# Normalisation statistics, loads, fills and the split of the expert weights inside the steps of the three stages, with three group rings

### Which function is being tuned?

```python
x = x + attn(layernorm(x), Wqkv, Wo, bo)            # 16 heads of 8, rotary, causal
x = x + xattn(layernorm(x), ctx, ...)               # 77 context tokens; a small MLP on the
                                                    # score statistics sets each head's temperature
x = x + ffn(layernorm(x), ...)                      # 8 experts, top 2, low-rank deltas on a shared FFN
# layernorm: (x - mean) / sqrt(var + 1e-5), no weights
```

### What was edited?

The three `inverse_std` blocks and `split_ffn` are gone. The chain of the statistics (`variance` and `inverse` on VectorE, `root` on ScalarE) runs seven times on parts of the 64 sequences: in front of self attention for 4 sequences, then inside its first steps for the next 12 and the last 48, in its last steps for the first 48 of the second normalisation, and in the same manner at the two other seams. X arrives in five parts, the first of 4 sequences; the constants of self attention follow in three sets, each with its own wait, and the constants of the later stages are issued inside the self attention steps. Twelve steps of self attention are unrolled ahead of its loop in place of four. The first context rows of cross attention are loaded at the end of self attention. The fills of `VA` and `mT` in cross attention are done slot by slot. To make room, the raw expert weights are loaded into the tiles `E1` and `E2` once cross attention is through with them, and split in its last steps; the rings of groups there go from 4 to 3 (slots from 16 to 12), and the ring of `VA` from 12 to 11.

```diff
-def inverse_std(nc, tag, X, ST, MEAN, RSTD, with_stats, load_more=None):
-
-
-    ctx = ExitStack()
-    with ctx:
-        ve = ctx.enter_context(nc.sbuf_tensor(tag + "_ve", [128, B], F32))
-        root = ctx.enter_context(nc.sbuf_tensor(tag + "_root", [128, B], F32))
-        y = ctx.enter_context(nc.sbuf_tensor(tag + "_y", [128, B], F32))
-        t = ctx.enter_context(nc.sbuf_tensor(tag + "_t", [128, B], F32))
-        loaded = [ctx.enter_context(nc.semaphore(f"{tag}_loaded{g}")) for g in range(4)]
-        gathered = ctx.enter_context(nc.semaphore(tag + "_gathered"))
-        step = ctx.enter_context(nc.semaphore(tag + "_step"))
-        rooted = ctx.enter_context(nc.semaphore(tag + "_rooted"))
-        block = ctx.enter_context(nc.Block())
-        if with_stats is not None:
-            @block.sync
-            def _(sp):
-                for g in range(4):
-                    sp.dma_start(X[:, g * 16 * C:(g + 1) * 16 * C].rearrange("t (b c) -> t b c", c=C),
-                                 with_stats[g * 16:(g + 1) * 16].rearrange("b t c -> t b c")).then_inc(loaded[g], 16)
-                load_more(sp)
-
-        @block.scalar
-        def _(act):
-            act.wait_ge(step, 3)
-            nc.scalar.activation(root[:], ve[:], ACT.Sqrt).then_inc(rooted, 1)
-
-        @block.vector
-        def _(dve):
-            if with_stats is not None:
-                for g in range(4):
-                    dve.wait_ge(loaded[g], 16)
-
-                    for b in range(16 * g, 16 * g + 16):
-                        row_stats(nc, X, ST, b).then_inc(gathered, 1)
-                dve.wait_ge(gathered, B)
-            s6 = ST[:].rearrange("t (b six) -> t b six", six=6)
-            mean_even, m2_even, mean_odd, m2_odd = s6[:, :, 1], s6[:, :, 2], s6[:, :, 4], s6[:, :, 5]
-            nc.vector.tensor_tensor(MEAN[:], mean_even, mean_odd, ALU.add)
-            nc.vector.tensor_tensor(t[:], mean_even, mean_odd, ALU.subtract)
-            nc.vector.tensor_tensor(ve[:], m2_even, m2_odd, ALU.add).then_inc(step, 1)
-            dve.wait_ge(step, 1)
-            nc.vector.tensor_scalar(MEAN[:], MEAN[:], 0.5, None, ALU.mult)
-            nc.vector.tensor_tensor(t[:], t[:], t[:], ALU.mult)
-            nc.vector.tensor_scalar(ve[:], ve[:], 1.0 / C, EPS, ALU.mult, ALU.add).then_inc(step, 1)
-            dve.wait_ge(step, 2)
-            nc.vector.scalar_tensor_tensor(ve[:], t[:], 0.25, ve[:], ALU.mult, ALU.add).then_inc(step, 1)
-            dve.wait_ge(rooted, 1)
-            nc.vector.reciprocal(y[:], root[:]).then_inc(step, 1)
-            dve.wait_ge(step, 4)
-            nc.vector.tensor_tensor(t[:], y[:], y[:], ALU.mult).then_inc(step, 1)
-            dve.wait_ge(step, 5)
-            nc.vector.tensor_tensor(t[:], t[:], ve[:], ALU.mult).then_inc(step, 1)
-            dve.wait_ge(step, 6)
-            nc.vector.tensor_scalar(t[:], t[:], -0.5, 1.5, ALU.mult, ALU.add).then_inc(step, 1)
-            dve.wait_ge(step, 7)
-            nc.vector.tensor_tensor(RSTD[:], t[:], y[:], ALU.mult).then_inc(step, 1)
-            dve.wait_ge(step, 8)
...
+LN_STEPS = 8
+
+
+class Moments:
+
+
+    def __init__(self, nc, ctx, ST, MEAN, RSTD):
+        self.nc, self.ST, self.MEAN, self.RSTD = nc, ST, MEAN, RSTD
+        self.ve = ctx.enter_context(nc.sbuf_tensor("ln_ve", [128, B], F32))
+        self.t = ctx.enter_context(nc.sbuf_tensor("ln_t", [128, B], F32))
+        self.step = ctx.enter_context(nc.semaphore("ln_step"))
+        self.rooted = ctx.enter_context(nc.semaphore("ln_rooted"))
+
+    def variance(self, dve, chain, first, last):
+
+        nc, at, n = self.nc, LN_STEPS * chain, last - first
+        s6 = self.ST[:, 6 * first:6 * last].rearrange("t (b six) -> t b six", six=6)
+        mean_even, m2_even, mean_odd, m2_odd = s6[:, :, 1], s6[:, :, 2], s6[:, :, 4], s6[:, :, 5]
+        mean, t, ve = self.MEAN[:, first:last], self.t[:, 0:n], self.ve[:, 0:n]
+        nc.vector.tensor_tensor(mean, mean_even, mean_odd, ALU.add)
+        nc.vector.tensor_tensor(t, mean_even, mean_odd, ALU.subtract)
+        nc.vector.tensor_tensor(ve, m2_even, m2_odd, ALU.add).then_inc(self.step, 1)
+        dve.wait_ge(self.step, at + 1)
+        nc.vector.tensor_scalar(mean, mean, 0.5, None, ALU.mult)
+        nc.vector.tensor_tensor(t, t, t, ALU.mult)
+        nc.vector.tensor_scalar(ve, ve, 1.0 / C, EPS, ALU.mult, ALU.add).then_inc(self.step, 1)
+        dve.wait_ge(self.step, at + 2)
+        nc.vector.scalar_tensor_tensor(ve, t, 0.25, ve, ALU.mult, ALU.add).then_inc(self.step, 1)
+
+    def root(self, act, chain, first, last):
+
+        n = last - first
+        act.wait_ge(self.step, LN_STEPS * chain + 3)
+        self.nc.scalar.activation(self.t[:, 0:n], self.ve[:, 0:n], ACT.Sqrt).then_inc(self.rooted, 1)
+
+    def inverse(self, dve, chain, first, last):
+
+        nc, at, n = self.nc, LN_STEPS * chain, last - first
+        y, t, ve = self.RSTD[:, first:last], self.t[:, 0:n], self.ve[:, 0:n]
+        dve.wait_ge(self.rooted, chain + 1)
+        nc.vector.reciprocal(y, t).then_inc(self.step, 1)
+        dve.wait_ge(self.step, at + 4)
+        nc.vector.tensor_tensor(t, y, y, ALU.mult).then_inc(self.step, 1)
+        dve.wait_ge(self.step, at + 5)
+        nc.vector.tensor_tensor(t, t, ve, ALU.mult).then_inc(self.step, 1)
+        dve.wait_ge(self.step, at + 6)
+        nc.vector.tensor_scalar(t, t, -0.5, 1.5, ALU.mult, ALU.add).then_inc(self.step, 1)
+        dve.wait_ge(self.step, at + 7)
+        nc.vector.tensor_tensor(y, t, y, ALU.mult).then_inc(self.step, 1)
+        dve.wait_ge(self.step, at + 8)
...
+        START = 12
+        FIRST_LOADS = ("ident", "wqkv")
+        ROPE_LOADS = ("cos", "sin")
+        OTHER_LOADS = tuple(n for n in SELF_CONSTANTS if n not in FIRST_LOADS + ROPE_LOADS)
+        CHUNKS = ((0, 4), (4, 16), (16, 32), (32, 48), (48, 64))
...
-            for n in range(-4, 4):
+            for n in range(-4, START):
                 step(n, n % RING, n // RING)
-            with eng.Fori(1, B // RING - 1) as i:
+            with eng.Fori(START // RING, B // RING - 1) as i:
...
+            load_x(0)
+            for name in FIRST_LOADS:
+                load(name, first_loaded)
+            for name in ROPE_LOADS:
+                load(name, rope_loaded)
+            load_x(1)
+            for name in OTHER_LOADS:
+                load(name, others_loaded)
+            for c in range(2, len(CHUNKS)):
+                load_x(c)
+            for b in range(2):
+                sp.wait_ge(shift_set, b + 1)
+                rows(b, b)
+                load_later(sp, b)
+            for b in range(2, 8):
+                rows(b, b % 2)
+                load_later(sp, b)
+            with sp.Fori(4, B // 2) as i:
                 for p in range(2):
                     rows(2 * i + p, p)
+            load_context(sp)
...
+            def fill_shift(p):
+                act.wait_ge(others_loaded, ALL_OTHERS)
+                nc.scalar.copy(shift[:, p], future[:].unsqueeze(1).to_broadcast([128, H, T])).then_inc(shift_set, 1)
+
+            ln.root(act, 0, 0, 4)
...
+                if n == -3:
+                    fill_shift(0)
+                    nc.scalar.copy(pick_row[:], identm[:]).then_inc(pick_set, 1)
+                if n == -2:
+                    ln.root(act, 1, 4, 16)
+                    fill_shift(1)
+                if n == START - 2:
+                    ln.root(act, 2, 16, B)
+                if n == B - 1:
+                    ln.root(act, 3, 0, 48)
...
+            gather(0, 0, 4)
+            dve.wait_ge(gathered, 4)
+            ln.variance(dve, 0, 0, 4)
+            ln.inverse(dve, 0, 0, 4)
...
+                if n == -3:
+                    gather(1, 4, 16)
+                    dve.wait_ge(gathered, 16)
+                    ln.variance(dve, 1, 4, 16)
+                if n == -1:
+                    ln.inverse(dve, 1, 4, 16)
+                if 0 <= n <= START - 3:
+                    first, last = 16 + 48 * n // (START - 2), 16 + 48 * (n + 1) // (START - 2)
+                    for c in range(2, 5):
+                        lo, hi = max(first, CHUNKS[c][0]), min(last, CHUNKS[c][1])
+                        if lo < hi:
+                            gather(c, lo, hi)
+                if n == START - 3:
+                    dve.wait_ge(gathered, B)
+                    ln.variance(dve, 2, 16, B)
+                if n == START - 1:
+                    ln.inverse(dve, 2, 16, B)
+                if n == B - 1:
+                    dve.wait_ge(rows_done, 48)
+                    ln.variance(dve, 3, 0, 48)
+                if n == B:
+                    ln.inverse(dve, 3, 0, 48)
...
-            pe.wait_ge(const_set, SPLIT)
+            pe.wait_ge(first_loaded, 32)
...
-    RINGS = 4
+    RINGS = 3
     SLOTS = RINGS * GROUP
     ROUNDS = B // GROUP
     LAG = GROUP + 3
     W = JH * TC
     PART = 265
-    VRING = 12
+    VRING = 11
     QRING = 4
     R8 = float(DK) ** 0.5
     HIDDEN = slice(3 * T, 3 * T + GROUP * H)
```

(192 more changed lines are left out.)

68 lines of the change are left out of this document (31 added, 37 removed).

### What does the profiler show before the change?

How to read it: one execution, slowest core, us unless ns; L and a number is a source line. 1 busy time by engine, 2 the same in 40 slices (tenths; PEclk the granted TensorE clock), 3 DMA queues, 4 the chain that set the end, 5 groups by cost and what they waited for, 6 DMA issues and landing times. The chain is left out here.

```text
span 1770.1 us, 42709 instructions
## 1 busy us (share of the span) xinstructions
PE 1641.4 (93%) x14274; PEld 1231.9 (70%) x14336; DVE 1232.2 (70%) x2839; ACT 924.0 (52%) x2183; POOL 880.6 (50%) x977
## 2 busy tenths in 40 slices
PE   0899999999977899999999999995999999999998
PEld 0455555555545666666666666555999999999998
DVE  4577777777755667776767767615787887887876
ACT  1345455445443566665666666644545555454453
POOL 0444444444426676776776767621343343443442
PEclk9999999999996899998999989987999999999999
DMA  6000000000000000000000000000000000000000
GB/s 170 2 2 1 1 1 1 1 1 1 1 7 6 4 7 6 7 7 6 7 7 6 7 6 7 2 2 1 8 8 7 9 6 9 9 6 9 9 6 13
DMA packets 26456, 16.60 MB, mean 9 GB/s; under 512 B 6194, under 2 KB 23667, under 8 KB 26355
## 3 DMA queue, kind: packets, MB, share of 16 engines
q1 hardware_dynamic: 26354, 15.29, 3.1%
HBM read 10.03 MB, written 4.19 MB: 8 GB/s over the span
## 5 line engine op out<-in xcount | busy, mean ns | idle before, releaser
L293 ACT ACTIVATE sa_P<-sa_SK 128x1024 f32<-128x1024 f32 x128 | 131.4, 1027 | 150.8 <-PE sa_SK L438 150.8
L1458 POOL TENSOR_TENSOR ff_zz<-ff_zt 128x256 f32<-128x256 f32 x32 | 38.4, 1199 | 319.4 <-DVE ff_zt L1655 319.4
L250 POOL TENSOR_TENSOR sa_KM<-sa_HQK,sc_headmask 128x512 fp32r<-128x512 f32 x64 | 66.6, 1041 | 245.7 <-ACT sa_HQK L288 245.7
L865 ACT ACTIVATE xa_P<-xa_SK 77x1024 f32<-77x1024 f32 x128 | 130.1, 1017 | 98.0 <-PE xa_SK L1157 97.7
L1526 ACT ACTIVATE ff_SG<-bank 128x512 f32<-128x512 f32 x128 | 76.8, 600 | 192.5 <-PE bank L1728 192.5
L1645 DVE TENSOR_TENSOR ff_GL<-ff_GU,ff_GH 128x512 fp32r<-128x512 f32 x128 | 147.7, 1173 | 27.4 <-ACT ff_GH L1531 27.1
L366 DVE TENSOR_REDUCE sa_mx<-sa_SQ 128x8 f32<-128x1024 f32 x128 | 156.6, 1223 | 11.1 <-PE sa_SQ L438 8.3
L1793 PE MATMUL bank<-fh_r,ff_GH 128*128 128x256 f32 x512 | 148.2, 290 | 0.0
L1726 PE MATMUL bank<-ff_ZH,fh_b 128*128 128x256 f32 x512 | 147.8, 289 | 0.0
L791 POOL TENSOR_TENSOR xa_QMH<-xa_QBH,xc_headmask 128x512 fp32r<-128x512 f32 x64 | 72.8, 1138 | 148.2 <-ACT xa_QBH L855 148.1
L1727 PE MATMUL bank<-ff_ZL,fh_b 128*128 128x256 f32 x512 | 145.1, 283 | 0.0
(11 more groups left out here) (259 smaller groups left out, 5381.2 us busy)
## 6 DMA issues: line engine op xcount, KB each, us to landing
xa_shift<-xa_row SPq DMA_DIRECT2D x256, 2.0 KB
out<-X SPq DMA_DIRECT2D x64, 64.0 KB, 1.5
xa_cx<-ctx SPq DMA_DIRECT2D x64, 38.5 KB
sa_shift<-sa_mT SPq DMA_DIRECT2D x64, 8.0 KB, 1.8
fr_b<-L_ffn_B SPq DMA_DIRECT2D x2, 256.0 KB, 3.9
fr_r<-down_a SPq DMA_DIRECT2D x1, 512.0 KB, 4.7
fr_w<-L_ffn_w_gate SPq DMA_DIRECT2D x1, 256.0 KB, 3.5
fr_w<-L_ffn_w_up SPq DMA_DIRECT2D x1, 256.0 KB, 3.6
```

Source lines behind the costliest of these rows:

```text
L293: nc.scalar.activation(P[:, 2 * (k % 2) + h, :], SK[:], ACT.Exp).then_inc(p_ready, 1)
L865: nc.scalar.activation(P[0:TC, (2 * b + h) % 4, :], SK[0:TC, :], ACT.Exp).then_inc(p_ready, 1)
```

### How fast was the old version?

| | before |
|---|---|
| median of 3 runs, us | 1767.89 (1767.62 to 1772.02) |
| profiled execution, its own time, us | 1771.94 |
| span of the profiled execution, us | 1770.1 |
| PE busy | 1641.4 us, 93% |
| DVE busy | 1232.2 us, 70% |
| ACT busy | 924.0 us, 52% |
| POOL busy | 880.6 us, 50% |

### Did it help?

The kernel now needs 2.3% less time.

| | before | after |
|---|---|---|
| median, us | 1768.88 (4 runs, 1767.62 to 1772.02) | 1728.77 (4 runs, 1724.94 to 1729.52) |
| ratio, 95% interval | | 0.977 (0.975 to 0.979) |
| profiled execution, its own time, us | 1771.94 | 1729.46 |
| span of the profiled execution, us | 1770.1 | 1727.7 |
| PE busy, us | 1641.4 | 1639.9 |

The account below looks back on a forecast made before the run. TensorE, busy 93% of the span, sets the pace inside the stages but stands still before self attention and at two seams: 1768 - 22 - 3 - 7 = 1736 us, taken to 1734 for the clock; 1722 to 1747 holds it 8 times in 10.

Parts of the forecast that it names:

- the start: Before self attention: first transpose from 40.8 to near 11 us, freeing 30 us, of which a net 22 us stay.
- The wait for the first 4 sequences: Before self attention: with 4 sequences loaded first, about 4 us for their data, an estimate from 16 landing at 7.5.
- The chain: Before self attention, between four statistics and the first normalised tile: at most 4.3 us, the gap of the middle seam.
- The first normalised tile: Before self attention, ahead of the first transpose: 1.9 us for this tile.
- The return in the ramp: First steps of self attention: fills (3.7 us), 12 statistics (2.4 us) and another chain bring back about 7 us.
- The other 48 statistics: Self attention steps where TensorE sets the pace: 9.6 us of VectorE work, counted as 1 us.
- The middle seam: Between self and cross attention: the chain leaves a 4.3 us gap, two chains return elsewhere, fills save a little; net -3 us.
- The clock after this seam: After the middle seam: shorter gaps could keep TensorE's granted clock up, so the forecast went from 1736 to 1734 us.
- The last seam: Between cross attention and FFN: of 10.0 us about 0.9 of entry stays and 2 come back; net -7 us.
- The rival, slower steps in cross attention: Three rings for four: 0.6 us slot wait in each of 64 steps, 38 us return, near 1774; slower by over 0.3%: 0.03.

### Why was the prediction right, and what it mis-sized?

The prediction was 1734 us with a range of 1722 to 1747; measured were 1728.77 us, 40.1 us less than before, where 34 were forecast. The mechanism it named, a start and two seams in which TensorE stands still, is the cause; it missed what a chain costs inside a steady step, and the clock did not do what it took off 2 us for.

**Main cause: the start.** The forecast was that the first transpose moves from 40.8 to about 11 us and that 22 us of this stay. It moved to 7.2 us, and 26.9 us were left at the end of steady self attention (23.3 to 25.7 us in three other kernels with the same self attention). With the old start put back alone the kernel took 1754.4 us, about 25 us more than the changed kernel by the ratios (0.991 against 0.977 of the kernel before), so the start is some 25 of the 40 us. Its size was under-estimated, and part by part:

- The wait for the first 4 sequences was priced at 4 us and was 3.65.
- The chain was priced at the whole 4.3 us of the old middle seam. On 4 sequences it took 2.2 us, from the end of the statistics at 4.52 us to the first normalised tile at 6.70 (its operations take 0.15 to 0.20 us there); the seam had held a block's entry and a chain on 64 sequences.
- The first normalised tile was priced at 1.9 us and took 0.35. The 1.90 us was no property of the operation: it ran beside GpSimd's fill of `VA` (1.86 us from 30.55 us in the kernel with the old start, the tile 1.90 us from 30.59). In the changed kernel the fill starts at 0.74 us and is over.
- The return in the ramp, where fills and 12 statistics now stand, was priced at 7 us and was 4.0: the first transpose came 33.6 us earlier and the first row of maxima (the piece of each step that goes through a small copy) 29.6 us earlier.
- The other 48 statistics, inside the steady steps, were priced at 1 us and cost nothing: steps of 7.0 to 7.1 us with them, 7.0 to 7.3 in the kernel before.

**What the prediction did not price: the chain in the middle of the stage.** It named the statistics there, not the chain behind them that turns the last 48 of them into mean and inverse deviation, and this cost 3.4 us: steps of 9.0, 8.2 and 7.8 us in place of 7.1 to 7.2. Two of VectorE's operations took 0.97 and 1.08 us where 0.24 is their time beside an idle GpSimd, and the low parts that TensorE needs came late: it waited 1.60 us for them. With a plain copy in place of that chain's square root only the middle step fell, to 7.1 us: 1.1 us belong to ScalarE's table loads, 2.3 to 2.6 to VectorE. In three other kernels with the same self attention the middle step took 9.6 to 9.7 us, with the granted clock at half for its first 3.3 us or so, and the chain cost 4.8 to 5.0 us. That a VectorE operation with two inputs in SBUF contends with a GpSimd operation that reads SBUF is what the Trainium skill says ("SBUF — State Buffer", section "Who interferes with whom"), and the trace agrees: both operations end within 0.1 us of GpSimd's. Each table load took 1.28 us, and the next operation started within 0.03 us of its end. The Trainium skill has about 1283 ns for the load and about 1380 ns of drain with it ("ScalarE: Activation LUTs", section "What ACT_TABLE_LOAD costs"); the load agrees, and of the drain this trace shows nothing.

**The middle seam, -3 us, was right.** From the last maxima row of self attention to the first transpose of cross attention the changed kernel gains another 3.0 us: 1.7 us are lost in the last steps, where a root and an inverse now stand, and 4.7 us are gained behind them.

**The clock after this seam, for which the prediction took off 2 us, did not change.** In the kernel before the mean granted clock is 0.59 from 521 to 531 us, 0.50 from 531 to 561 and 0.73 from 561 to 566. Counted as full clock (2.4 GHz) or half (1.2 GHz), that is half clock from about 523 to 564 us. The windows before, and after the change (columns: window, us, busy time of PE, PEld, DVE, ACT, POOL, then PEclk, DMA share, GB/s):

```profile
521.00:531.00 10.00, 3.27 (x12) 1.65 (x12) 5.47 (x15) 1.99 (x4) 4.07 (x5) 0.59 0.08 22
531.00:561.00 30.00, 22.86 (x93) 16.52 (x94) 15.05 (x28) 10.73 (x34) 17.46 (x21) 0.50 0.02 6
561.00:566.00 5.00, 4.13 (x21) 2.67 (x19) 2.23 (x6) 2.32 (x8) 1.93 (x4) 0.73 0.00 0
```

```profile
480.00:496.00 16.00, 12.30 (x127) 7.04 (x125) 7.36 (x28) 7.54 (x14) 0.00 (x0) 0.91 0.05 12
496.00:506.00 10.00, 6.27 (x29) 3.89 (x29) 2.57 (x13) 3.65 (x14) 5.98 (x21) 0.50 0.03 8
506.00:536.00 30.00, 23.39 (x89) 16.39 (x86) 16.83 (x34) 9.93 (x31) 15.09 (x27) 0.53 0.02 5
536.00:541.00 5.00, 4.57 (x32) 3.48 (x33) 3.90 (x7) 0.98 (x5) 4.86 (x9) 1.00 0.03 10
```

After the change that is half clock from about 493 to 534 us. The half clock moved with the seam and lasted as long, 41 us both times, though TensorE's wait ahead of its first instruction of cross attention fell from 5.3 to 1.4 us. In five more kernels with the changed seam it lasted 34 to 41 us.

**The last seam, -7 us, was right in kind and near in size.** From the last statistic of cross attention to the first normalised tile of the FFN it went from 10.0 to 2.2 us. With the split of the weights put back into a block it was 6.2 us, so that the split and the chain gave 4.0 and 3.8 us. Only the last two weights (1.21 and 0.28 us) still stand between the stages.

**The rival, slower steps in cross attention with three rings in place of four, did not happen.** The steps repeat in fours, most often of 8.6, 8.6, 9.1 and 11.2 us, in both kernels; from the eleventh transpose to the sixty-first they average 9.6 us in both. In 590 us of the stage TensorE's waits sum to 15.0 us before and 15.6 after, for the same pieces of work, and none of them is a slot. From its first transpose to its last statistic the stage took 675.7 us before and 674.5 after; this 1.2 us is less than executions of the same cross attention differ by (667.6 to 677.5 us in four other kernels, the shortest at the highest granted clock, 0.93).

**Not forecast: 3.6 us in the FFN**, from 38.8 us ahead at its first tile to 42.4 at the end. 2.2 of them lie in its steady steps, 16.7 us in place of 16.8 with TensorE busy all the time; all five further kernels made from the changed one have this too. The other 1.4 us are at the two ends of the FFN, and three of these five kernels do not have them. Exchanging the places of the high and low weights left the step at 16.7 us, and so did an unused tile that puts the FFN's own tiles back to their old places. Code of another length ahead of the FFN did not move it either. Whether the place of the weights as a whole sets it was not tried; the cause stays open.

**The later loads moved in one batch were worth nothing.** In the kernel before, moving the loads of the later stages into self attention in one batch brought the first transpose forward by 9.4 us, but the kernel took 1776.9 us, a ratio of 1.002 (1.000 to 1.004): TensorE waited 9.1 us for a small copy in the same queue behind the batch, and one step took 19.0 us. The changed kernel sends two or three of these loads between two of those copies and has no such wait.

### What carries over to other kernels?

At a start or a seam, look for the piece that the first useful instruction needs and serve it alone: here 4 of 64 sequences and two constants, and the first transpose came at 7.2 in place of 40.8 us. What is moved into a steady step is free where the engine has slack and no one waits for it soon (48 statistics, 0 us), and is paid where a chain of small operations stands ahead of the part that the pacing engine waits for (one chain of 13 operations, 3.4 us). Loads that leave a start must not share a queue with a small transfer that each step needs, or must go out a few at a time between two of them: here 29 in one batch made TensorE wait 9.1 us, and two or three at a time did not.

### What did the runs show of the hardware?

- A VectorE operation of 0.24 us took 0.97 to 1.10 us when it started beside a GpSimd operation of 1.04 us, and one of 0.35 us took 1.90 beside a fill of 1.86 us. The mean durations of a group hide this; the timeline of both engines shows it.
- A DMA issue took about half a microsecond on the issuing queue: the 29 loads put into self attention in one batch went out from 73.98 to 89.27 us, and what stood behind them in the queue waited for all of them.
- A loss of TensorE work inside a stage can cost twice: in the kernel with the batch of loads the granted clock was 0.50 from 90 to 95 us and 0.61 from 95 to 102 us, during and behind the wait. The step of self attention that holds two table loads took 8.2 us at full clock and 9.6 to 9.7 us in three executions in which the clock fell to half at its start.
- The stretch at half clock behind the seam to cross attention did not shrink with the gap: TensorE's wait was 5.3 us before and 1.4 after, the stretch 41 us both times.
- The rate of matmuls of one shape at full clock differs by about 1% between two kernels (279 and 283 ns in the products up, 282 and 279 in those down), with the same instructions.
